# GpSimd's products for two scanned tiles at once, with rings of two pairs, in a language-model tower on one core

### Which function is being tuned?

```python
deltaA  = jnp.exp(dt[..., None] * A)
deltaBu = dt[..., None] * Bm[:, :, None, :] * xconv[..., None]
_, h = jax.lax.associative_scan(combine, (deltaA, deltaBu), axis=1)   # a2*(a1,b1) + b2 along the tokens
y = jnp.einsum('bldn,bln->bld', h, Cm) + xconv * Dskip
y = y * jax.nn.silu(z)
```

### What does the change do?

GpSimd takes two scanned tiles with one instruction of 1024 columns, the C row being read twice through a broadcast. The tile rings of h and g become rings of two pairs, each pair in one contiguous piece of memory. TensorE adds a tile into y four tiles behind instead of two, and the steps that follow the end of a group move by two tiles.

```diff
-    Y_LAG = 2
+    Y_LAG = 4
-    EVAC_AT = 2
-    YT_AT = [4, 6, 8, 10]
-    SKIP_AT = [6, 8, 10, 12]
+    EVAC_AT = 4
+    YT_AT = [6, 8, 10, 12]
+    SKIP_AT = [8, 10, 12, 13]
...
-        xt = sb("xt", [P, 2, C])
+        rows_sb = sb("rows_sb", [P, 4, C])
+        xt, yt = rows_sb[:, 0:2, :], rows_sb[:, 2:4, :]
...
-        h_buf = [hT[:, 0:GW], hT[:, GW:2 * GW], h_arena, h_own[:, :]]
-        g_buf = [xt[:, :, :].rearrange("p k c -> p (k c)"), yt[:, :, :].rearrange("p k c -> p (k c)"),
-                 g_arena[:, 0, :], g_arena[:, 1, :]]
+        h_pair = [hT[:, :].rearrange("p (k w) -> p k w", w=GW), h_arena]
+        g_pair = [rows_sb[:, :, :].rearrange("p k c -> p (k c)").rearrange("p (k w) -> p k w", w=GW), g_own[:, :, :]]
+        h_buf = [h_pair[k // 2][:, k % 2, :] for k in range(HSL)]
+        g_buf = [g_pair[k // 2][:, k % 2, :] for k in range(GSL)]
...
-            def product(u):
-                q, d = u // ND, u % ND
+            def products(u):
+                q, d, k = u // ND, u % ND, u // 2 % 2
                 if d == 0:
                     pool.wait_ge(c_in[q % CSL], 16 * (q // CSL) + 16)
-                pool.wait_ge(s["scan_ready"], u + 1)
+                pool.wait_ge(s["scan_ready"], u + 2)
                 if u >= GSL:
-                    pool.wait_ge(s["g_used"], u - GSL + 1)
-                nc.gpsimd.tensor_tensor(g_buf[u % GSL], h_buf[u % HSL], c_bc[:, q % CSL, :],
-                                        ALU.mult).then_inc(s["g_ready"], 1)
+                    pool.wait_ge(s["g_used"], u - GSL + 2)
+                nc.gpsimd.tensor_tensor(g_pair[k], h_pair[k], bc(c_bc[:, q % CSL, :], 1, 2, GW),
+                                        ALU.mult).then_inc(s["g_ready"], 2)
...
-                    product(g * STEP_TILES + v)
+                    if v % 2 == 0:
+                        products(g * STEP_TILES + v)
```

More of the change, by code:

```diff
@@ L140, in tower_kernel @@
         hT = sb("hT", [P, KH * P])
-        yt = sb("yt", [P, 2, C])
         c_bc = sb("c_bc", [P, CSL, GW])
-        h_own = sb("h_own", [P, GW])
+        g_own = sb("g_own", [P, 2, GW])
         warm = sb("warm", [P, 1])
@@ L198, in tower_kernel @@
         turn_sb = carve(ND, GW)
-        h_arena = carve(GW)
-        g_arena = carve(2, GW)
+        h_arena = carve(2, GW)
         x2T = hact[:, :]
         decay = [decay_all[:, k, :] for k in range(ASL)]
-        h_buf = [hT[:, 0:GW], hT[:, GW:2 * GW], h_arena, h_own[:, :]]
-        g_buf = [xt[:, :, :].rearrange("p k c -> p (k c)"), yt[:, :, :].rearrange("p k c -> p (k c)"),
-                 g_arena[:, 0, :], g_arena[:, 1, :]]
+        h_pair = [hT[:, :].rearrange("p (k w) -> p k w", w=GW), h_arena]
+        g_pair = [rows_sb[:, :, :].rearrange("p k c -> p (k c)").rearrange("p (k w) -> p k w", w=GW), g_own[:, :, :]]
+        h_buf = [h_pair[k // 2][:, k % 2, :] for k in range(HSL)]
+        g_buf = [g_pair[k // 2][:, k % 2, :] for k in range(GSL)]
         dtu = yg = turn_sb
```

### Where does the old version spend its time?

How to read it: one execution, slowest core, us unless ns; L and a number is a source line. 1 busy time by engine, 2 the same in 40 slices (tenths; PEclk the granted TensorE clock), 3 DMA queues, 4 the chain that set the end, 5 groups by cost and what they waited for, 6 DMA issues and landing times. The chain is left out here.

```text
span 953.6 us, 14980 instructions
## 1 busy us (share of the span) xinstructions
PE 750.9 (79%) x4658; PEld 629.0 (66%) x4659; DVE 591.4 (62%) x955; ACT 557.7 (58%) x837; POOL 518.6 (54%) x422
## 2 busy tenths in 40 slices
PE   0786794188787888698868796546999999999993
PEld 0343341176666787687758784346899999999992
DVE  3837853599889989898989985381333333333331
ACT  0356866499996789777986890004444444444530
POOL 4506335589996799688977892001333333333331
PEclk9988886589999989897999896667999999999997
DMA  5100000111111114212241320425522122122223
GB/s 124 35 12 2 0 2 1 44 35 55 45 56 34 55 68 142 80 59 65 89 133 44 121 79 0 173 5 166 154 37 40 33 33 44 33 33 38 39 28 104
DMA packets 45867, 55.83 MB, mean 59 GB/s; under 512 B 15408, under 2 KB 33328, under 8 KB 45664
## 3 DMA queue, kind: packets, MB, share of 16 engines
q1 hardware_dynamic: 37568, 42.97, 14.7%
q0 software_dynamic: 8256, 12.33, 7.8%
HBM read 45.71 MB, written 11.67 MB: 60 GB/s over the span
## 5 line engine op out<-in xcount | busy, mean ns | idle before, releaser
L667 ACT ACTIVATE arena<-arena 128x512 f32<-128x512 f32 x256 | 181.2, 710 | 60.3 <-PE bank L1211 58.3
L1211 PE MATMUL bank<-ident,arena 128*128 128x128 f32 x1024 | 170.0, 293 | 44.1 <-ACT arena L667 16.3
L673 ACT ACTIVATE arena<-arena 128x508 f32<-128x508 f32 x256 | 179.9, 705 | 11.1 <-DVE arena L888 11.1
L1211 PEld LDWEIGHTS bank<-ident,arena 128*128 128x128 f32 x1024 | 128.0, 152 | 62.9 <-ACT arena L667 35.1
L903 DVE TENSOR_TENSOR_SCAN hT<-arena,bank 128x512 f32<-128x512 f32 x128 | 153.1, 1209 | 11.6 <-PE bank L1211 6.0
L537 POOL DMA_INDIRECT sums<-yt,to_u x39 | 61.9, 1588 | 176.2 <-DVE from_u L1079 88.1
L1127 PEld LDWEIGHTS bank<-xT,arena 128*128 128x128 f32 x1248 | 147.2, 194 | 7.2 <-ACT arena L729 3.4
L1127 PE MATMUL bank<-xT,arena 128*128 128x128 f32 x1248 | 147.7, 277 | 4.7 <-ACT xT L724 4.7
L1086 DVE TENSOR_TENSOR bank<-bank,b1T 128x512 f32<-128x512 f32 x78 | 54.6, 700 | 82.6 <-PE bank L1127 82.6
L729 ACT ACTIVATE arena<-arena 128x2048 f32 x39 | 74.5, 1910 | 37.8 <-SPq L403 30.3
L494 POOL TENSOR_TENSOR arena<-h_own,c_bc 128x512 f32<-128x512 f32 x64 | 81.8, 1279 | 17.4 <-DVE h_own L903 14.9
(11 more groups left out here) (169 smaller groups left out, 1111.4 us busy)
## 6 DMA issues: line engine op xcount, KB each, us to landing
c_bc<-c_rows SPq DMA_DIRECT2D x64, 256.0 KB, 3.2
arena<-in_w SPq DMA_DIRECT2D x16, 1024.0 KB, 6.8
sums<-h_res SPq DMA_DIRECT2D x4, 512.0 KB, 4.5
expert_in<-arena SPq DMA_DIRECT2D x4, 512.0 KB, 4.3
arena<-in_w_in SPq DMA_DIRECT2D x1, 1024.0 KB, 5.3
h_res<-in_b SPq DMA_DIRECT2D x1, 1024.0 KB, 9.4
xt<-expert_in,from_u POOLq DMA_INDIRECT x39, 2.8
sums<-yt,to_u POOLq DMA_INDIRECT x39, 3.8
```

The lines of the kernel that those rows point to most:

```text
L667: nc.scalar.activation(wT[:, q % WSL, j, :], dtuT[:, g % 2, j, :], ACT.Copy, scale=bT[:, j, q:q + 1]).then_inc(s["wT_ready"], 1)
L673: nc.scalar.activation(seqs(decay[u % ASL])[:, :, 1:L], seqs(dt_sb[:, g, d, :])[:, :, 1:L], ACT.Exp, scale=a_sb[:, d, n:n + 1]).then_inc(s ...
L1211: ins = nc.tensor.transpose(dbt_ps[u % DSL][:, bass.ts(j, P)], wT[:, q % WSL, j, bass.ts(d, P)], ident[:, :])
```

### How fast was the old version?

| | |
|---|---|
| median of 3 runs | 951.95 us (lowest 947.85, highest 951.97) |
| profiled execution | 955.6 us, span 953.6 us, mean granted TensorE clock 0.894 |
| scan stage in the trace | about 193 to 579 us |
| busy over the span | PE 750.9, DVE 591.4, ACT 557.7, POOL 518.6 us |
| GpSimd products | 256 of 128x512, 1276 to 1283 ns each |
| VectorE scans | 256 of 128x512, 1209 ns each |

### Faster or slower?

The kernel now needs 9.1% more time.

The changed kernel takes 1038.79 us (median of 4 runs, 1035.98 to 1039.73) beside 951.96 us for the kernel before in the same runs: a ratio of 1.0914, 95% interval 1.0874 to 1.0955, slower by 86.8 us. The profiled execution has a span of 1037.3 us beside 953.6.

The account below looks back on a forecast made before the run. GpSimd bounds the scan stage's start before the change; afterwards a ring of scans, TensorE and product, 1.54 us a tile. Four groups, 14 + 3 x 14 = 56 us more, gave 1006 us, between 972 and 1036.

Parts of the forecast that it names:

- The direction and the cause: Scan stage: products wait for one turn-back and one y sum, 1.1 us, after their second scan; slower, chance 0.89.
- The length of the chain: Scan stage: 2.44 us two scans, 1.2 TensorE, 2.5 product; 6.15 us per two pairs, 1.54 us a tile.
- The sum over the groups: Scan stage, four groups of 64 tiles: 14 us more in the first, 14 in each later one, 56 us.
- The ring's own part: First group of the scan stage, 64 tiles at the ring's rate: 98 us instead of some 84.
- the other work that comes on top of it: Three later groups: VectorE's other work and TensorE clock gaps partly added to the ring, 114 us each instead of 100.
- The way in which it might have ended not slower: Scan stage: wide product near 2.2 us, scans far enough ahead to hide TensorE; about 945 us; chance of faster 0.06.

### Why was the prediction right in direction and chain, and too low in size?

**The direction and the cause were right.** The prediction said that a product would no longer start when its second scan ends but after one turn-back (the transposes that bring a later tile's product with B into PSUM for its scan) and one sum of y, both TensorE's, and that the scans of the next pair but one would wait for the whole product. These waits close into a ring. The changed kernel is 86.8 us slower (1038.79 against 951.96 us, ratio 1.0914), and GpSimd's idle time ended by TensorE's sum went from 17.5 to 129.4 us. This is the main cause: with only two pairs of product buffers, and y summed four tiles behind, the sum that frees a pair stands in TensorE's order behind a turn-back that needs the pair's last scan. A third pair of product buffers, with the lag, TensorE's order and the wide product kept, took the time to 974.4 us, that is 64.4 of the 86.8 us. The other 22 us were not traced to one thing: pairs with the old schedule, y summed two tiles behind, took 961.7 us, and single tiles with the new schedule, y summed four tiles behind, 964.3, so each half alone costs 11 to 13 us.

**The length of the chain was right, in part by luck.** Predicted was 6.15 us for two wide products: 2.44 for two scans, 1.2 for TensorE and 2.5 for the product. Measured in quiet stretches, where nothing but the work on tiles stands between two products, was 6.22: two scans of 2.33 us together, 1.39 us until TensorE's sum is done and handed over, 2.37 us of product and 0.13 us of hand-over. Scans and product were put 0.1 us too long each, TensorE 0.2 us too short, and the last hand-over was left out, so the sum is better than its terms. Two links were also tested by themselves: summing y before the turn-back made the turn 5.11 us and the time 997.6 us, and handing on the first half of a product early took the time to 987.8 us.

**The sum over the groups was wrong, and it is the step that failed.** The stage works in four groups of 64 tiles, that is 32 pairs each. The prediction gave every group 14 us more: 98 instead of 84 us in the first, and 114 instead of 100 in the three later ones, since other work would be "partly added" to a ring of 98 us. That gives +56 us. Added to 951.95 it is 1008 us; the 1006 that was written down is 2 us off its own sum. The range ended at 1036 us, 3 us short. Measured were +23.5, +21.0, +21.4 and +17.1 us, together 83.0. The ring's own part was near (99.5 us a group beside 98). The mis-sized term is the other work that comes on top of it: put at nothing in the first group and at 16 us in each later one, 48 us in all, it came to 8.0, 23.2, 23.6 and 15.8 us, 70.6 in all.

The extra was taken between unlike things: the whole old group on one side, with the steps that it did not hide, and the new ring with none or a part of them on the other. Here is such a step in the kernel before, in the second group. GpSimd waits 1.76 us for VectorE, which is at the skip and gate of the group before, and two products take 4.28 us (289.21 to 293.49) instead of 2.48:

```profile
289.21 1.28 POOL L494 TENSOR_TENSOR arena<-h_own,c_bc 128x512 f32<-128x512 f32 x1 [1.76 <-DVE h_own L903]
290.44 1.29 POOL L494 TENSOR_TENSOR xt<-hT,c_bc 128x512 f32<-128x512 f32 x1
293.49 1.27 POOL L494 TENSOR_TENSOR yt<-hT,c_bc 128x512 f32<-128x512 f32 x1 [1.76 <-DVE hT L903]
```

Parted in this way, a group of the kernel before is 32 pairs at 2.48 us, 79.4 us, and the rest is what its steps add; a group of the changed kernel is 32 pairs at 3.11 us, 99.5 us, and its rest.

| group | before | its rest | changed | its rest |
|---|---|---|---|---|
| first | 84.0 | 4.7 | 107.5 | 8.0 |
| second | 101.6 | 22.3 | 122.7 | 23.2 |
| third | 101.7 | 22.4 | 123.1 | 23.6 |
| fourth | 98.3 | 18.9 | 115.4 | 15.8 |

- The rests stayed nearly what they were, 68.3 us in all before and 70.6 after. The increase should have been taken from quiet stretch to quiet stretch and applied to all 128 pairs: 128 x 0.63 = 81 us, of the 83.0 that the stage lost.
- That these two agree so well is partly chance, as the parts of a group differ. In the second group the four pairs in which GpSimd also makes the next group's inputs take 17.3 us instead of 16.2, which is less than the 2.5 us that the ring would add, and the first two pairs take 9.9 instead of 5.7, which is more.
- In the first group, too, the old 84 us held 4.7 us beyond the quiet rate, nearly all of it where GpSimd makes the next group's inputs, and the 98 us had no room for them. Besides, TensorE's clock was lower there than before: granted 0.93 in the group's window beside 0.99. Three of the first six turns of the ring took 7.3, 7.3 and 7.0 us instead of 6.2, 2.9 us more in all. Each holds a stretch in which the granted clock was about half, the lower level of 1.2 GHz, and in which four weight loads took 0.87 instead of 0.42 to 0.47 us. Ahead of the first, from 194.96 to 198.37 us, the clock was granted in full and TensorE was busy for 1.81 of the 3.41 us.

The first of these stretches, as a window (busy us of each engine, granted clock, DMA share, GB/s) and in the timeline of the changed kernel, where GpSimd is idle for 2.65 us instead of 1.24:

```profile
198.35:201.80 3.45, 3.45 (x19) 3.45 (x18) 2.93 (x3) 3.45 (x7) 0.80 (x2) 0.51 0.32 76
```

```profile
199.17 0.87 PEld L1212 LDWEIGHTS bank<-ident,arena 128*128 128x128 f32 x4
...
201.47 2.38 POOL L494 TENSOR_TENSOR rows_sb<-hT,c_bc 128x1024 f32<-128x1024 f32 x1 [2.65 <-PE bank L1225]
```

**The way in which it might have ended not slower** needed a wide product of 2.2 us and scans far enough ahead to hide TensorE. The product took 2.37 us, and the scans cannot get ahead: they wait for a pair that this product frees. Even with y summed two tiles behind, which takes TensorE out, two wide products take 5.06 us in quiet stretches, and four narrow ones 4.96. From start to start in a row a wide product takes 2.33 us and two narrow ones 2.48; this saving is more than spent on waiting for a whole pair.

**What stays open.** With the third pair of buffers 22.6 us are left. In its trace the scan stage is 18.6 us longer than before, 16.9 of them in the three later groups, where the steps between groups stand; no run took these apart further. With wide products and the old schedule 10.7 us are left; there the stage is 6.3 us longer, spread over all four groups, and about 6 us is what 64 turns at 5.06 instead of 4.96 us would add (an estimate from these rows). The 13 us of single tiles with the new schedule were not parted into the later sum and the later steps at a group's end. With the sum ahead of the turn-back the three later groups stayed at 108 to 115 us though the quiet stretches were repaired; that TensorE's other work pushes the sum out is read from the waits and was not tried by itself. Why the clock was lower in the first group was not tried either.

### What carries over to other kernels?

Handing tiles on in pairs while the ring keeps its size in bytes halves the number of steps by which one engine may run ahead; then follow each wait on a freed buffer to the instruction that frees it, and to what stands ahead of that in its engine's order. If the path comes back to the same pair, add up that loop and divide by the pairs in it: that is the new rate, whatever the engines' busy shares say. Take the extra per step against the quiet rate of the old kernel, not against its average, and multiply it by all the steps: here the steps that were already exposed stayed exposed, and this gives 81 of the 83 us. And a lag that costs little in a ring of single tiles (13 us here) can cost several times that in a ring of pairs (77 us here).

### What did the runs show of the hardware?

- GpSimd multiplications of 1024 columns, one after the other, started 2.33 us apart (each took 2.37 us), and two of 512 columns took 2.48 (starts 1.24 us apart). So 0.15 us is saved a pair, with the C row read twice through a broadcast; no run had the wide product without the broadcast.
- VectorE's multiplication of two tiles in SBUF (the gate) took 0.69 us when it started while GpSimd was idle, first row. Started inside a wide product it took up to 2.50 us, and ended about 0.55 us after that product had:

```profile
326.51 0.69 DVE L918 TENSOR_TENSOR arena<-arena 128x512 f32<-128x512 f32 x1
```

```profile
320.70 2.35 POOL L494 TENSOR_TENSOR rows_sb<-hT,c_bc 128x1024 f32<-128x1024 f32 x1 [3.07 <-PE bank L1225]
...
321.10 2.50 DVE L918 TENSOR_TENSOR arena<-arena 128x512 f32<-128x512 f32 x1
```

The Trainium skill, page "SBUF — State Buffer", section "SBUF: two separate sides", says that a VectorE operation with two SBUF inputs and a GpSimd operation that reads SBUF lock each other out for a whole instruction. By that rule, the trace agrees: the wait grew with the length of GpSimd's instruction (the longest of these multiplications was 1.37 us beside products of 1.28 us, and 2.50 us beside products of 2.37). The scans, which read one tile from SBUF and one from PSUM, took 1.19 to 1.22 us throughout. The twelve multiplications in the stage took 18.6 us instead of 14.7, so they account for 3.9 us more of VectorE's busy time and not for the 83.0.
